# Second x loaded ahead of the key weights, second key maxima row-tiled in pairs of banks, V, K and Q products issued in halves

## The edit

- **Loads.** x1 gets slot 2 and is loaded right behind the mask; the key weights (wk) take x0's slot, each chunk as x0's chunk is split. The high and low splits are dealt out anew, and TensorE makes the first queries of x1 ahead of the keys of x0.
- **First scores of batch 1.** The block-diagonal keys `kb`, their memset and the four copies into them are gone; `kT_hi` holds both batches. For each group of four heads and each pair of heads, eight matmuls of 32 rows and 128 columns go into two banks, and VectorE takes the maxima bank by bank, a bank now being one head's four tiles.
- **Halves.** V, K and Q products can be issued as chunks 0 and 1 (`FRONT`) and 2 and 3 (`BACK`), with other work between.
- **Order.** The remainders of the keys are copied by ScalarE; the transposes and copies of the quantized rhs come earlier; three conversions to bf16 in the tail go from VectorE to ScalarE, one rounding from ScalarE to VectorE. The warm-up has 54 matmuls for 64. The list of banks follows the new order. The product functions for K and Q take `ks` as `values` does; VectorE's maxima follow the new tiles (same size, 128x512). The lists of VectorE and ScalarE and the tail's are reordered likewise, and left out here but for ScalarE's first lines.

```diff
+WARM_UP = 54
 ROUND = 12582912.0
...
-        kb = sb("kb", [P, KC, HG, P], F32R, attending)
+        kT_hi = sb("kT_hi", [P, B, KC, P], F32R, attending)
         kT_lo = sb("kT_lo", [P, B, KC, P], F32R, attending)
...
-        SLOT = {"x0": 0, "wq": 1, "wk": 2, "wv": 3, "x1": 0, "wo": 1, "rhs": 2, "x1_again": 0, "wo_spare": 1}
+        SLOT = {"x0": 0, "wq": 1, "x1": 2, "wv": 3, "wk": 0, "wo": 1, "rhs": 0, "x1_again": 2, "wo_spare": 1}
...
+            load(sp, "x1", xT_in[1])
+            load_by_chunk_over(sp, "x0", "wk", wkT)
             load(sp, "wv", wvT)
             sp.dma_start(cond_s[:, :], condT).then_inc(small_in, 16)
             sp.dma_start(wc_s[:, :], wcT).then_inc(small_in, 16)
...
             fill_selector(pool)
-            fill_keys(pool)
+            split_lo(pool, nc.gpsimd, "wq", 0)
+            split_lo(pool, nc.gpsimd, "x0", 1)
             split_lo(pool, nc.gpsimd, "x0", 2)
+            split_lo(pool, nc.gpsimd, "wq", 2)
             split_lo(pool, nc.gpsimd, "wq", 3)
-            split_lo(pool, nc.gpsimd, "wk", 2)
             split_lo(pool, nc.gpsimd, "x1", 2)
+            split_lo(pool, nc.gpsimd, "wk", 3)
             split_lo(pool, nc.gpsimd, "wv", 0)
             split_lo(pool, nc.gpsimd, "wv", 3)
-            split_lo(pool, nc.gpsimd, "wv", 1)
             split_lo(pool, nc.gpsimd, "wv", 2)
...
             split_hi(act, "wq", 2)
             split_hi(act, "x0", 3)
             split_hi(act, "wq", 3)
+            split_hi(act, "x1", 0)
+            split_hi(act, "x1", 1)
+            split_hi(act, "x1", 2)
+            split_hi(act, "x1", 3)
             split_hi(act, "wk", 0)
             split_hi(act, "wk", 1)
+            q_high(act, 0, 0, bank[4])
             split_hi(act, "wk", 2)
-            split_hi(act, "x1", 0)
             split_hi(act, "wk", 3)
-            split_hi(act, "x1", 1)
-            q_high(act, 0, 0, bank[4])
             q_high(act, 0, 1, bank[5])
-            split_hi(act, "x1", 2)
-            split_hi(act, "x1", 3)
             q_high(act, 0, 2, bank[6])
+            split_hi(act, "wv", 0)
             q_high(act, 0, 3, bank[7])
-            keys_high(act, 0, bank[2])
-            split_hi(act, "wv", 0)
             split_hi(act, "wv", 1)
             split_hi(act, "wv", 2)
             split_hi(act, "wv", 3)
+            keys_high(act, 0, bank[2])
...
                 pe.wait_ge(s_lo["x0"][k], 1)
+                for c in range(KC):
+                    nc.tensor.matmul(bank[4 + c][:, :], hi(WQ, k)[:, cols[c]], x_lo(0, k), start=False, stop=False)
                 pe.wait_ge(s_lo["wq"][k], 1)
                 for c in range(KC):
-                    psum = bank[4 + c][:, :]
-                    nc.tensor.matmul(psum, hi(WQ, k)[:, cols[c]], x_lo(0, k), start=False, stop=False)
-                    last = nc.tensor.matmul(psum, lo(WQ, k)[:, cols[c]], x_hi(0, k),
+                    last = nc.tensor.matmul(bank[4 + c][:, :], lo(WQ, k)[:, cols[c]], x_hi(0, k),
                                             start=False, stop=(k == KC - 1))
                     if k == KC - 1:
...
             first_queries(3)
+            queries(pe, 1, 0, bank[3])
             keys(pe, 0, bank[2])
-            queries(pe, 1, 0, bank[3])
             pe.wait_ge(q_lo, n4(0, 1))
             queries(pe, 1, 1, bank[5])
...
+                def begun(ks, *item):
+                    return bank_of(*item) if ks is BACK else place(*item)
+
+                def values(b, ks=ALL):
+                    psum = begun(ks, "V", b)
 
...
-                    product3(psum[:, :], lambda k: x_hi(b, k)[:, last_keys], lambda k: x_lo(b, k)[:, last_keys],
-                             lambda k: hi(WV, k), lambda k: lo(WV, k), arrived).then_inc(v_mm, 1)
-
-                def next_keys(b):
-                    keys(pe, b, place("K", b))
-
-                def next_queries(b, c):
-                    queries(pe, b, c, place("Q", b, c))
+                    last = product3(psum[:, :], lambda k: x_hi(b, k)[:, last_keys], lambda k: x_lo(b, k)[:, last_keys],
+                                    lambda k: hi(WV, k), lambda k: lo(WV, k), arrived, ks)
+                    if ks is not FRONT:
+                        last.then_inc(v_mm, 1)
+
+                def next_keys(b, ks=ALL):
+                    keys(pe, b, begun(ks, "K", b), ks)
...
                 def key_of(b, g, r):
-                    return kb[head(r), g, r, :] if b else kT_hi[head(r), g, :]
+                    return kT_hi[head(r), b, g, :]
...
-                def max_scores_of_tile(c, t):
-
-                    if t == 0:
+                def max_scores_of_pair(c, pair):
+
+                    if pair == 0:
                         pe.wait_ge(q_hi, n4(1, c))
-                    if c == 0 and t == 0:
-                        pe.wait_ge(kb_act, 3)
-                        pe.wait_ge(kb_dve, 2)
-                    nc.tensor.matmul(place("MX", 1, c, t)[:, :], q_of(1, c)[:, 0, t * P:(t + 1) * P],
-                                     kb[:, c, :, :].rearrange("p r k -> p (r k)"),
-                                     start=True, stop=True).then_inc(s_mm, 1)
+                    if c == 0 and pair == 0:
+                        pe.wait_ge(kb_act, 2)
+                    heads = (2 * pair, 2 * pair + 1)
+                    psums = [place("MX", 1, c, r) for r in heads]
+                    for t in range(ST):
+                        for r, psum in zip(heads, psums):
+                            last = nc.tensor.matmul(psum[:, t * P:(t + 1) * P],
+                                                    q_of(1, c)[head(r), 0, t * P:(t + 1) * P], key_of(1, c, r),
+                                                    start=True, stop=True)
+                            if t == ST - 1:
+                                last.then_inc(s_mm, 1)
...
 
+                key_blocks(0)
                 key_remainders(0)
-                key_blocks(0)
+                values(0, FRONT)
                 max_scores(0)
-                next_queries(1, 2)
+                values(0, BACK)
+                next_keys(1, FRONT)
                 max_scores(1)
-                next_keys(1)
-                values(0)
+                next_keys(1, BACK)
+                next_queries(1, 2, FRONT)
+                next_queries(1, 2, BACK)
                 maxima_rows(0, 0)
                 max_scores(2)
+                next_queries(1, 3, FRONT)
+                next_queries(1, 3, BACK)
+                scores(0, 0)
+                values(1, FRONT)
+                values(1, BACK)
+                max_scores(3)
                 key_blocks(1)
-                next_queries(1, 3)
-                scores(0, 0)
-                values(1)
-                max_scores(3)
                 weigh_values(0, 0)
-                max_scores_of_tile(0, 0)
-                max_scores_of_tile(0, 1)
+                max_scores_of_pair(0, 0)
                 maxima_rows(0, 1)
                 scores(0, 1)
-                max_scores_of_tile(0, 2)
-                max_scores_of_tile(0, 3)
+                rhs_transpose(pe, 0, place("RQ", 0))
+                max_scores_of_pair(0, 1)
                 key_remainders(1)
-                max_scores_of_tile(1, 0)
-                max_scores_of_tile(1, 1)
                 scores(0, 2)
+                max_scores_of_pair(1, 0)
                 weigh_values(0, 1)
-                max_scores_of_tile(1, 2)
-                max_scores_of_tile(1, 3)
-                mod_products(pe, place("MOD", 0))
-                max_scores_of_tile(2, 0)
+                max_scores_of_pair(1, 1)
+                max_scores_of_pair(2, 0)
                 maxima_rows(1, 0)
                 scores(0, 3)
                 weigh_values(0, 2)
-                rhs_transpose(pe, 0, place("RQ", 0))
-                max_scores_of_tile(2, 1)
-                max_scores_of_tile(2, 2)
-                max_scores_of_tile(2, 3)
-                max_scores_of_tile(3, 0)
+                rhs_transpose(pe, 1, place("RQ", 1))
+                max_scores_of_pair(2, 1)
+                max_scores_of_pair(3, 0)
+                scores(1, 0)
+                max_scores_of_pair(3, 1)
                 weigh_values(0, 3)
-                scores(1, 0)
-                max_scores_of_tile(3, 1)
+                maxima_rows(1, 1)
                 rhs_scale_rows(pe, place("RS", 0))
-                max_scores_of_tile(3, 2)
-                max_scores_of_tile(3, 3)
+                mod_products(pe, place("MOD", 0))
                 scores(1, 1)
+                rhs_transpose(pe, 2, place("RQ", 2))
                 weigh_values(1, 0)
-                maxima_rows(1, 1)
+                scores(1, 2)
+                rhs_transpose(pe, 3, place("RQ", 3))
                 weigh_values(1, 1)
-                scores(1, 2)
+                scores(1, 3)
+                weigh_values(1, 2)
+                weigh_values(1, 3)
                 all_split(pe, "wo")
...
                 def key_block(b):
```

(112 more changed lines are left out.)

170 lines of the change are left out of this document (56 added, 114 removed), and 15 rows, old and new, of the table WORK.

## The computation

```python
q, k, v = (proj(Wq), proj(Wk), proj(Wv))            # 16 heads of 32, 512 tokens, 512 wide
scores = jnp.einsum('bhsd,bhtd->bhst', q, k) * scale
scores = jnp.where(mask[None, None, :, :], -jnp.inf, scores)
attn = jax.nn.softmax(scores, axis=-1)
out = jnp.einsum('bhst,bhtd->bhsd', attn, v).transpose(0, 2, 1, 3).reshape(B, S, E) @ Wo.T
xn = out / jnp.sqrt(jnp.mean(out * out, axis=-1, keepdims=True) + EPS) * rms_scale
xn = xn * (1.0 + sc[:, None, :]) + shift[:, None, :]   # sc, shift from silu(conditioning) @ Wc.T + bc
# feed-forward in int8: rows of xn and columns of rhs scaled by their absolute maximum
acc = dot(round(xn / lhs_scale), round(rhs / rhs_scale))
result = x + acc * lhs_scale * rhs_scale
```

## The kernel as it stood

| | |
|---|---|
| time, median of 3 (lowest to highest) | 140.76 us (130.76 to 141.9) |
| the profiled execution: its time; span of its slowest core | 132.59 us; 131.0 us |
| span of the eight cores | 126.8 to 131.0 us |
| busy over the span | PE 88%, DVE 74%, ACT 58%, POOL 40% |
| chain that ended last | PE 49%, DVE 16%, issue 14%, DMA 7% (the mask), ACT 5% |
| TensorE from 34 to 55 us, from 80 to 98 us | busy 21.00 of 21 us, 18.00 of 18 us |
| L924, first scores of batch 1, 16 matmuls of 512 columns | 7.0 us busy, mean 466 ns |
| L1310, the maxima of their tiles on VectorE, 16 | 10.2 us busy, mean 679 ns |
| L350, copies of the quantized rhs on VectorE, 4 | 1.7 us busy, mean 415 ns |

### One profiled run, no edit

The page is one execution under the profiler, slowest core; times in us unless marked ns, Lnnn a source line. Parts: engine busy times, 40 slices in busy tenths (PEclk is TensorE's granted clock), DMA queues, the critical chain, the costliest instruction groups (busy, mean ns, idle before and its releaser), DMA issues.

```text
span 131.0 us, 2898 instructions; the slowest of 8 cores (126.8 to 131.0 us)
## 1 busy us (share of the span) xinstructions
PE 115.7 (88%) x836; PEld 78.0 (59%) x836; DVE 96.6 (74%) x200; ACT 76.4 (58%) x129; POOL 52.1 (40%) x66
## 2 busy tenths in 40 slices
PE   5999899686999999999998989999999999959700
PEld 5977677474878877464353544754876787534300
DVE  0448669999898692766567699217998999999940
ACT  4559169954027656862736499867255596996100
POOL 6854432692000800490000035740068954496400
PEclk9999999999599999999999999999999999999996
DMA  2999999992000000000005999000000000004561
GB/s 64 206 307 282 315 305 311 282 338 86 0 0 5 0 0 0 5 3 0 0 6 98 212 289 363 10 5 0 0 0 0 3 0 5 0 3 157 217 232 56
DMA packets 7433, 13.64 MB, mean 104 GB/s; under 512 B 746, under 2 KB 1514, under 8 KB 7412
## 3 DMA queue, kind: packets, MB, share of 16 engines
q1 hardware_dynamic: 7412, 13.39, 34.0%
HBM read 11.29 MB, written 2.11 MB: 102 GB/s over the span
## 4 chain that ended last, share of the span: by engine, by line
PE 49%; DVE 16%; issue 14%; DMA 7%; ACT 5%; SPq 3%; DVEq 1%; POOL 0%; ACTq 0%; POOLq 0%
DMA mask<-in_mask 7%; PE bank L201 7%; PE bank L969 6%; PE bank L202 6%; PE bank L203 6%; PE bank L981 5%; PE bank L924 3%; PE four_banks L947 3%; SPq L552 3%; PE four_banks L911 2%; DVE amax L407 2%; DVE xT L232 2%; PE bank L932 2%; DVE q_parts L523 1%; DVE tiles_over L471 1%
## 5 line engine op out<-in xcount | busy, mean ns | idle before, releaser
L1492 POOL TENSOR_TENSOR O_lo<-stage,O_hi 128x256 fp32r<-128x256 f32 x16 | 12.9, 825 | 21.3 <-ACT O_hi L1159 21.3
L1142 ACT ACTIVATE pr<-four_banks 128x1024 f32<-128x1024 f32 x12 | 11.6, 1022 | 3.5 <-PE four_banks L956 2.8
L1301 DVE TENSOR_REDUCE mx<-four_banks 128x8 f32<-128x1024 f32 x8 | 9.4, 1221 | 4.9 <-PE four_banks L911 4.9
L1310 DVE TENSOR_REDUCE mx<-bank 128x4 f32<-128x512 f32 x16 | 10.2, 679 | 3.8 <-PE bank L924 2.8
L227 ACT ACTIVATE WT<-stage 128x512 fp32r<-128x512 f32 x12 | 9.3, 805 | 4.8 <-DMA stage<-in_L_cond_Wk 3.2
L232 POOL TENSOR_TENSOR WT<-stage,WT 128x512 fp32r<-128x512 f32 x6 | 8.2, 1376 | 6.1 <-ACT WT L227 6.1
L519 ACT ACTIVATE q_parts<-bank 128x512 fp32r<-128x512 f32 x7 | 3.9, 594 | 8.0 <-PE bank L203 8.0
L1150 ACT ACTIVATE stage<-bank 128x512 f32<-128x512 f32 x8 | 4.7, 596 | 6.7 <-PE bank L969 6.7
L232 DVE TENSOR_TENSOR WT<-stage,WT 128x512 fp32r<-128x512 f32 x6 | 5.9, 982 | 3.2 <-ACT WT L227 3.2
L232 POOL TENSOR_TENSOR WT_o<-stage,WT_o 128x512 fp32r<-128x512 f32 x4 | 5.0, 1278 | 8.1 <-ACT WT_o L227 8.1
L232 DVE TENSOR_TENSOR xT<-stage,xT 128x512 fp32r<-128x512 f32 x6 | 5.5, 916 | 3.6 <-ACT xT L227 3.6
(11 more groups left out here) (180 smaller groups left out, 333.1 us busy)
## 6 DMA issues: line engine op xcount, KB each, us to landing
stage<-in_xT SPq DMA_DIRECT2D x8, 256.0 KB, 7.3
stage<-in_x SPq DMA_DIRECT2D x2, 1024.0 KB, 9.9
out<-stage SPq DMA_DIRECT2D x7, 256.0 KB, 2.2
stage<-in_L_cond_Wq SPq DMA_DIRECT2D x4, 256.0 KB, 6.4
stage<-in_L_cond_Wk SPq DMA_DIRECT2D x4, 256.0 KB, 9.9
stage<-in_L_cond_Wv SPq DMA_DIRECT2D x4, 256.0 KB, 7.8
stage<-in_L_cond_Wo SPq DMA_DIRECT2D x1, 1024.0 KB, 10.9
stage<-in_L_ffn_rhs SPq DMA_DIRECT2D x1, 1024.0 KB, 11.0
```

The lines of the kernel that those rows point to most:

```text
L1142: nc.scalar.activation(pr[:, heads, :], four_banks[:, heads, :], ACT.Exp, scale=SCALE).then_inc(a_ex, 1)
L1301: nc.vector.reduce_max(mx[:, :, heads, c].rearrange("p t r -> p r t"), four_banks[:, heads, :].rearrange("p r (t k) -> p r t k", k=P), AX. ...
L1310: nc.vector.reduce_max(mx[:, t, :, c], bank_of("MX", 1, c, t)[:, :].rearrange("p (r k) -> p r k", k=P), AX.X).then_inc(s_mx, 1)
L1492: ns.tensor_tensor(O_lo[:, g, tok], ou(b, g, tok), O_hi[:, g, tok].bitcast(F32), ALU.subtract).then_inc(n_olo, 1)
```

## Measured

The edit cost 8.6% of the run time.

| | kernel before | changed kernel |
|---|---|---|
| median of 4 (lowest to highest) | 136.02 us (130.76 to 141.9) | 142.05 us (141.52 to 142.61) |
| ratio (95% interval) | | 1.0859 (1.0714 to 1.1004) |
| span of the slowest core in the profiled execution | 131.0 us | 140.0 us |
| TensorE busy, VectorE busy on that core | 115.7, 96.6 us | 128.8, 93.6 us |

Executions come in two kinds, all pairs of cores at a granted TensorE clock near full, or one pair or more at 0.81 from early on, and the kernel before had both (130.76 and 131.28 against 140.76 and 141.9 us) while the changed one had only the second. So the kernel is slower by 8.6% when it is set against the kernel before at the full clock, which is what the ratio does (142.27 us, the mean of 142.61 and 141.93 of the changed kernel, to 131.02, the mean of 130.76 and 131.28). By the medians of the table it is 4.4%.

The account below looks back on a forecast made before the run. TensorE was taken to bound the kernel from about 34 to 98 us, with waits before and a VectorE-heavy tail. Savings 2.3 + 2.2 + 1.4 = 5.9 us, less about 1, gave 4.9 off 130.76: 125.9 us, range 122.5 to 131.0.

Parts of the forecast that it names:

- something that fewer gaps may give back: Clock at half behind the key wait in the earlier trace; fewer gaps may return a little more, no size given.
- counter-case: Eight pairs each wait 0.68 us for VectorE, late keys delay 2 us: 5.4 + 2 us lost, 132.3 us; slower: 0.08.
- Start: Ahead of the full scores: second x comes earlier, half the value product fills the key wait; 2.3 us off.
- Middle: Second maxima: 64 small row-tiled products replace sixteen large ones, 4 to 4.8 us against 6.6; about 2.2 us less.
- 1 us of it given back: Allowance of about 1 us for new waits of pairs on two banks at once, subtracted from the summed savings.
- the 6.6 us that the forecast booked for the large ones: Time assumed for the sixteen 512-column products for the second maxima, against 4 to 4.8 us for the small ones.
- Tail: Three conversions leave VectorE for ScalarE, two copies move forward, one rounding comes; 1.4 us off a nearly full VectorE.

Follow-up runs that it names:

- the first runs: Changed kernel with x zero on four cores, 140.68 us; with old start, 131.51; kernel before with new start, 142.86; changed with 64 warm-ups and old product order, 137.07.

## Review

### Why the prediction was wrong

**The main cause.** The forecast was 125.9 us and faster; measured were 142.05 us and a ratio of 1.0859 to the kernel before at full clock. The main cause is the granted clock of TensorE, 0.81 of 2.4 GHz on six cores of the changed kernel's profile from 11 or 22 us on, where the profiled execution of the kernel before had 0.966 to 0.990 on all eight. In all six executions of the changed kernel that were recorded by core, three or four of the four pairs had it. TensorE was full before, so the loss goes straight into the time: cores at 0.81 took 137.0 to 140.0 us, the two spared ones 127.4 and 130.6 us. That the clock and not the work is the difference is shown at an equal clock: on a chip on which both kernels had low pairs in every execution, their medians were 142.52 and 141.94 us, the ratio 1.0057 (1.0024 to 1.0091). And with 64 warm-ups and the old order of the first products put back, the changed kernel took 132.2 to 133.2 us in the three of six executions at full clock, the kernel before beside it 131.08.

**What brings the clock down** is known in part. How often it falls hangs on the chip or the occasion, which were not told apart: one chip had low pairs in all 7 executions of the kernel before, the other in 6 of 30 on two occasions. On the latter the kernel before with the new start (x1 loaded before the key weights, splits dealt out anew, 54 warm-ups, new order of first products) had them in 6 of 6, beside 4 of 13 without it. Equal odds would give this in 0.8% of cases, and it was one of three such comparisons. The changed kernel with the old start had them in 2 of 10, with only the old order of the first products and 64 warm-ups put back in 3 of 6; the kernel before with the new order of the first products alone in 2 of 12. So the start as a whole most likely makes the low clock more frequent, none of its parts was shown to do so alone, and the number of warm-ups and the order of loads and splits stay open. The first measurement had some luck in it as well: 6 of 6 executions low for the changed kernel and 2 of 5 for the kernel before, a draw that equal odds give in 6% of cases, and on the other chip it would have shown almost no difference. That the clock hangs on what the arrays compute is suggested and not shown: with x zero on four cores no pair of these fell, but only one of the two pairs could have been expected to (0 of 6, for 3 of 6 with the new start and data).

The Trainium skill, TensorE: Matmul & The Clock Gate, section "Seeing it yourself", describes a peak-current limiter that takes a whole die to 13/16, 0.8125, once a third core of it runs dense matmuls, and says that all-zero operands don't trip it. The 0.81 agrees with the traces, and nothing here speaks against the harmless zeros. That the whole die goes down does not agree: pairs of cores fell one by one, (6,7) at 0.813 and 0.814 with (4,5) at 0.984 and 0.979. Nor does it come whenever three cores are busy: in 24 of 30 executions of the kernel before on one chip, real data on all eight cores, no pair had it. Nor do two busy cores always escape: (4,5) fell in five of six executions in which (6,7) multiplied zeros for x, though their weights were as ever.

**The first step that failed** is that the kernel before was taken at 130.76 us, and the changed one was forecast for the same clock. The times of before already had two groups, 130.76 against 140.76 and 141.9 us, and the profile of a TensorE at 88% busy on eight cores says which resource the second group is about. The forecast mentioned the clock only as something that fewer gaps may give back. A rival "the same work, at the slower group's clock, 141 to 142 us" belonged into it, with a chance near the share of that group. The forecast's own counter-case of 132.3 us lay outside its range, too, which ended at 131.0.

**The steps of the sum** didn't add up either, and would not have without the 0.81. At full clock the changed kernel gains nothing: 127.4 for 127.0 and 130.6 for 129.0 us on the two spared cores, and with the old start put back 1.0027 (0.9981 to 1.0073).

- *Start, 2.3 us off, for a wait of 1.61 us for the second x and one of 0.94 us for the copied keys.* Both were read from the slowest core, and only it had the first. On core 5, the same in clock before and after, the key wait went away, but a later mask (1.35 us of waiting for 0.95) and a new wait for the gathering matrix (0.54) took its place, 1.89 us before and after. A term as large as these waits was put at nothing: behind the key wait the clock fell to 0.50 on four of eight cores. The three of them without the wait for x began the first full scores at 46.43 to 47.33 us, the four without the fall at 44.71 to 45.23. In the nearly whole change at full clock (64 warm-ups, old order of the first products) no core had this fall, and the slowest began them at 45.40 us for 48.51, some 0.5 us of it a product moved behind them. So the slowest core did gain about 2.6 us there, in part by way of the clock.
- *Middle, 2.2 us off, 1 us of it given back.* The price was nearly right: the small products are busy 1.75 us less than the large ones (5.19 for 6.94 on core 5; the 6.6 us that the forecast booked for the large ones stand in no row). The waits were mis-sized: TensorE waited 2.1 us for the maxima on VectorE, where it had waited 0.3 us before, as each pair needs two of three rotating banks and each bank a reduction of 0.69 us. These 1.8 us eat the whole saving. That was the first half of the stated counter-case, at a third of its size (5.4 us). And here, too, the half clock was missing from the sum: in the same execution without 0.81 the clock fell to 0.50 in the middle on four of eight cores, in the changed kernel with the old start on six of eight, and the time from the first full scores to the last product rose from 74.1 us to between 76.1 and 77.6 us on the four (0.5 us of it the moved product). What the start had given on the slowest core was lost again.
- *Tail, 1.4 us off.* VectorE's busy time from 98 us to the end fell by 0.42 us on core 5 (23.64 to 23.22), and the last product for the output began at 119.35 for 118.86 us. The conversions went to ScalarE, where one takes 0.72 us for 0.42 on VectorE, on the same chain of row after row: TensorE waited 1.9 us for VectorE there, and then 1.6 us for ScalarE and 0.4 for VectorE. Moving an operation along a chain didn't shorten the chain.

### What to carry to other kernels

When the times of a kernel fall in two groups, find out what sets the group before weighing microseconds: here the group is worth 11 us and the whole change nothing. Judge a change at equal granted clock, core by core, and ask separately whether it changes how often the clock falls. Where small products replace large ones, the reader of their banks can be the next limit: count what it needs for each bank before booking the saved product time. Read a wait on every core before booking it, and look at what the clock does behind it: here the half clock that followed a wait of 0.94 us cost more than the wait.

### What the runs showed of the hardware

- The clock of 0.81 comes to pairs of cores, (0,1), (2,3), (4,5), (6,7), each on its own, sometimes one and sometimes all four. In the changed kernel's profile it sets in at 11 or 22 us and stays to the end, but for stretches at 0.50.
- The same kernel had low pairs in 7 of 7 executions on one chip and in 6 of 30 on another, on three occasions in all. On the second chip (4,5) and (6,7) were the only ones to fall on the first occasion, and (2,3) on the second.
- With x zero no pair fell, in 12 chances of which only the 6 of (6,7) tell, since (2,3) didn't fall with data either; and a single pair with data fell in 5 of 6 while its neighbours on the die had x zero.
- One low pair sets the time: in the thirteen executions of the kernel before beside the first runs, 141.06 to 142.1 us with a single pair at 0.81, 130.38 to 132.77 us without.
- Behind a wait of TensorE of 0.94 us the clock fell to 0.50 for some 3 us on four of eight cores, and stayed at 1.00 on the others, which had the same wait. In the kernel before such a fall put the first full scores 1.2 us later or more (46.43 to 48.51 us for 44.71 to 45.23).
